# Second layernorm of an attention block in finer pieces, and the row maxima joined and scaled elsewhere

**Profiler page.** One profiled execution on the slowest core, in us unless ns is written; L12 is line 12 of the kernel. 1 busy time (PEld: TensorE's weight loads), 2 busy tenths in 40 slices (PEclk: granted clock), 3 DMA queues, 4 the chain that ended last, 5 costly groups with the idle time before them and its releaser, 6 DMA issues.

```text
span 2057.5 us, 40076 instructions
## 1 busy us (share of the span) xinstructions
PE 1781.8 (87%) x14812; PEld 1025.6 (50%) x14812; DVE 1504.7 (73%) x2123; ACT 1117.4 (54%) x1696; POOL 1010.6 (49%) x717
## 2 busy tenths in 40 slices
PE   7885999999998999999899999989998779781069
PEld 6773444544554455455455545545554357440058
DVE  5674677787778777877877776787778556797876
ACT  1322666656565655666566566556556424896700
POOL 0041766666666666666666666666666500231000
PEclk9997999999999999999999999999999989996579
DMA  8341000001000100100010011001001000234533
GB/s 288 126 157 37 8 20 14 19 15 40 14 21 14 40 16 18 33 21 20 15 40 14 17 30 27 16 17 41 14 16 31 28 13 0 114 148 153 181 98 122
DMA packets 68492, 105.78 MB, mean 51 GB/s; under 512 B 11249, under 2 KB 51825, under 8 KB 68337
## 3 DMA queue, kind: packets, MB, share of 16 engines
q1 hardware_dynamic: 56224, 85.43, 13.1%
q10 hardware_dynamic: 10704, 12.99, 1.8%
q0 software_dynamic: 1408, 5.24, 0.8%
HBM read 51.52 MB, written 31.46 MB: 40 GB/s over the span
## 4 chain that ended last, share of the span: by engine, by line
PE 60%; issue 16%; DVE 10%; ACT 9%; POOL 4%; SPq 0%; ACTq 0%; DMA 0%; DVEq 0%; POOLq 0%
PE ps L548 14%; PE ps L562 13%; PE ps L504 10%; PE ps L591 5%; ACT probs L756 4%; PE ps L582 4%; PE ps L688 4%; PE ps L525 4%; POOL psum_p L421 3%; PE ps L450 2%; DVE nmax L1052 2%; PE ps L573 2%; ACT gq L869 2%; ACT ubuf L851 1%; DVE inv L1066 1%
## 5 line engine op out<-in xcount | busy, mean ns | idle before, releaser
L756 ACT ACTIVATE probs<-ps,sc 128x640 f32<-128x640 f32 x640 | 508.7, 795 | 543.1 <-PE ps L548 542.9
L421 POOL TENSOR_TENSOR psum_p<-psum_p,probs 128x640 f32<-128x640 f32 x384 | 594.8, 1549 | 267.6 <-ACT probs L756 252.8
L1052 DVE TENSOR_REDUCE nmax<-ps 128x2 f32<-128x640 f32 x640 | 521.6, 815 | 193.3 <-PE ps L525 185.1
L562 PE MATMUL ps<-probs,v_part 128*64 128x320 f32 x2560 | 421.7, 451 | 0.0
L421 POOL TENSOR_TENSOR psum_p<-probs 128x640 f32<-128x640 f32 x128 | 197.2, 1540 | 227.8 <-ACT probs L756 227.8
L562 PEld LDWEIGHTS ps<-probs,v_part 128*64 128x64 f32 x2560 | 156.9, 137 | 164.7 <-issue 82.8
L525 PE MATMUL ps<-KH,QH 64*128 64x320 f16 x1280 | 195.3, 301 | 50.2 <-DVE nmax L1052 49.2
L548 PE MATMUL ps<-QH,KL 64*128 64x320 f16 x1280 | 192.9, 297 | 0.0
L548 PE MATMUL ps<-QH,dk_hi 64*128 64x320 f16 x1024 | 159.7, 308 | 18.2 <-ACT probs L756 13.8
L688 PE MATMUL ps<-down_hi,oh 128*128 128x256 f16 x240 | 66.7, 278 | 112.3 <-DVE ol L1284 112.3
L548 PEld LDWEIGHTS ps<-QH,dk_hi 64*128 64x128 f16 x1024 | 49.8, 93 | 221.7 <-ACT probs L756 111.5
(11 more groups left out here) (187 smaller groups left out, 3450.7 us busy)
## 6 DMA issues: line engine op xcount, KB each, us to landing
inv_all<-inv SPq DMA_DIRECT2D x504, 40.0 KB, 1.9
xbuf<-x_t SPq DMA_DIRECT2D x32, 512.0 KB, 3.3
u_scratch<-ubuf SPq DMA_DIRECT2D x48, 320.0 KB, 2.2
uin<-u_scratch SPq DMA_DIRECT2D x30, 512.0 KB, 4.4
h_scratch<-h_all POOLq DMA_DIRECT2D x8, 640.0 KB, 3.9
h<-h_scratch SPq DMA_DIRECT2D x8, 640.0 KB, 4.4
h_scratch<-h SPq DMA_DIRECT2D x8, 640.0 KB, 3.5
hin<-h_scratch SPq DMA_DIRECT2D x10, 512.0 KB, 5.0
```

The lines of the kernel that those rows point to most:

```text
L421: pool.tensor_tensor(dst, src, probs[:, N % RING, :, :], ALU.add).then_inc(sum_done, 1)
L562: last = mm(av[64 * h:64 * h + 64, :], v_part[S // 2 % 2][:, j, c:c + 64], probs[:, N % RING, h, :], start=j == 0, stop=j == TT - 1)
L756: fn(probs[:, N % RING, :, :], score, ACT.Exp, scale=S_SCORE).then_inc(prob_ready, 1)
L1052: v.tensor_reduce(nmax[:, half, 2 * t:2 * t + 2], peak, op=ALU.max, axis=AX.X, negate=True).then_inc(top_free, 1)
```

**Starting point.**

- time, median of 3 runs: 2048.65 us (2044.47 to 2053.27)
- profiled execution: its time / its span: 2059.19 us / 2057.5 us
- busy PE / DVE / ACT / POOL: 1781.8 (87%) / 1504.7 (73%) / 1117.4 (54%) / 1010.6 us (49%)
- chain that ended last: PE 60%, issue 16%, DVE 10%, ACT 9%, POOL 4%

**Task.**

```
h = einsum('bhid,oi,od->bho', x, weighted_sum, weight)     # x: (8, 512, 256, 4)
h = concatenate([h, txt], axis=1)                          # (8, 640, 256)
h = h + attention(layernorm(h))                            # 16 heads of 64, softmax over 640 keys
h = h + ffn(layernorm(h))                                  # quantised: 768 wide, 4-bit weights, 16-bit activations
```

**Change tried.** The two halves of a maximum are written side by side (`nmax` has a new last axis, and one buffer for even and one for odd slots), and one `tensor_reduce` with min along that axis joins them, in place of a `tensor_tensor` of two tiles. The scaling into `nm_cols` is done by ScalarE, after the first exponential of part 4 and before `save_half`, in place of VectorE. The second layernorm's pieces run in slots 2 to 6, cut finer; the O jobs for the first four pairs go from slots 7 and 0 to slots 7, 0 and 1, the L jobs to slots 5 to 7, and the store and load of h one slot later.

```
-        nmax = place("nmax", [128, 2, 2 * TT], F32)
+        nmax = place("nmax", [128, 2, 2 * TT, 2], F32)
...
-                use = {(1, 3): ("O", b - 1, 1, 0), (1, 4): ("O", b - 1, 1, 1), (2, 0): ("O", b - 1, 1, 2), (2, 3): ("O", b - 1, 1, 3),
-                       (3, 0): ("O", b - 1, 1, 4), (5, 0): ("L", b - 1, 0), (5, 3): ("L", b - 1, 1), (5, 4): ("L", b - 1, 2),
-                       (6, 0): ("L", b - 1, 3), (6, 3): ("L", b - 1, 4), (7, 0): ("O", b, 0, 0), (7, 3): ("O", b, 0, 1),
-                       (7, 4): ("O", b, 0, 2), (0, 0): ("O", b - 1, 0, 3), (0, 3): ("O", b - 1, 0, 4)}.get((s, p))
+                use = {(1, 4): ("O", b - 1, 1, 0), (2, 0): ("O", b - 1, 1, 1), (2, 3): ("O", b - 1, 1, 2), (3, 0): ("O", b - 1, 1, 3),
+                       (3, 3): ("O", b - 1, 1, 4), (5, 4): ("L", b - 1, 0), (6, 0): ("L", b - 1, 1), (6, 3): ("L", b - 1, 2),
+                       (7, 0): ("L", b - 1, 3), (7, 3): ("L", b - 1, 4), (7, 4): ("O", b, 0, 0), (0, 0): ("O", b - 1, 0, 1),
+                       (0, 3): ("O", b - 1, 0, 2), (1, 0): ("O", b - 1, 0, 3), (1, 3): ("O", b - 1, 0, 4)}.get((s, p))
...
-                if s == 4 and b:
+                if s == 5 and b:
                     store_h(b - 1)
                     load_h(b)
...
+            def to_unit(S):
+                act.wait_ge(nmax_joined, S + 1)
+                if S:
+                    act.wait_ge(proj_full, n_proj["row", S - 1] + 1)
+                dst = nm_cols[:, :, :].rearrange("p t (h c) -> p t h c", h=2)[:, :, :, 0]
+                fn(dst, nmax_all[:, :].rearrange("p (t h) -> p t h", h=2), ACT.Copy, scale=1.0 / M_UNIT).then_inc(nm_ready, 1)
...
                     exponentials(N)
                     if p == 1 and S:
                         save_half(2 * S - 1)
+                    if p == 4 and S + 1 < SLOTS:
+                        to_unit(S + 1)
                     if p == 4:
                         save_half(2 * S)
...
-                v.tensor_reduce(nmax[:, half, 2 * t:2 * t + 2], peak, op=ALU.max, axis=AX.X, negate=True).then_inc(top_free, 1)
-
-            def to_unit(S):
+                v.tensor_reduce(nmax[:, S % 2, 2 * t:2 * t + 2, half], peak, op=ALU.max, axis=AX.X, negate=True).then_inc(top_free, 1)
+
+            def join_halves(S):
                 dve.wait_ge(top_free, n_top(S, 9) + 1)
-                v.tensor_tensor(nmax_all[:, :], nmax[:, 0, :], nmax[:, 1, :], ALU.min).then_inc(nmax_joined, 1)
-                dve.wait_ge(nmax_joined, S + 1)
                 if S:
-                    dve.wait_ge(proj_full, n_proj["row", S - 1] + 1)
-                dst = nm_cols[:, :, :].rearrange("p t (h c) -> p t h c", h=2)[:, :, :, 0]
-                v.tensor_scalar(dst, nmax_all[:, :].rearrange("p (t h) -> p t h", h=2), 1.0 / M_UNIT, None, ALU.mult).then_inc(nm_ready, 1)
+                    dve.wait_ge(nm_ready, S)
+                v.tensor_reduce(nmax_all[:, :], nmax[:, S % 2, :, :], op=ALU.min, axis=AX.X).then_inc(nmax_joined, 1)
...
             def second_norm(b, s, p):
 
-                if (s, p) in ((1, 4), (2, 0), (2, 3), (3, 0), (3, 1)):
-                    moments2(b, ((1, 4), (2, 0), (2, 3), (3, 0), (3, 1)).index((s, p)))
-                if (s, p) == (3, 1):
+                tiles = ((2, 0), (2, 3), (3, 0), (3, 1), (3, 4))
+                if (s, p) in tiles:
+                    moments2(b, tiles.index((s, p)))
+                if (s, p) == (4, 0):
                     row_moments(link2[b])
-                if (s, p) == (3, 2):
-                    first_step(link2[b])
-                if (s, p) == (3, 4):
-                    next_steps(link2[b])
-                if s == 4 and p < 3:
-                    normalise2(b, ((0, 1), (2,), (3, 4))[p])
+                if (s, p) == (4, 1):
+                    first_guess(link2[b])
+                if (s, p) == (4, 2):
+                    first_step_half(link2[b])
                 if (s, p) == (4, 4):
+                    first_step_rest(link2[b])
+                if (s, p) in ((5, 0), (5, 1)):
+                    next_step(link2[b])
+                if s == 5 and p >= 2:
+                    normalise2(b, ((0, 1), (2,), (3, 4))[p - 2])
+                if (s, p) == (6, 1):
                     maximum2(b)
```

More of the change, by code:

```diff
@@ L277, in build @@
         PROJ_USES += [("inv", SLOTS - 1)]
-        SMALL_USES += [("O", B - 1, 0, 3), ("O", B - 1, 0, 4), ("sum", SLOTS - 1)]
+        SMALL_USES += [("O", B - 1, 0, i) for i in range(1, TT)] + [("sum", SLOTS - 1)]
         SMALL_USES += [("O", B - 1, 1, i) for i in range(TT)] + [("L", B - 1, i) for i in range(TT)]
@@ L642, in _ @@
                 pe_slot(S)
-            small_fill(("O", B - 1, 0, 3))
+            small_fill(("O", B - 1, 0, 1))
             for u in (7, 8, 9):
                 attend(10 * SLOTS - 10 + u)
-            small_fill(("O", B - 1, 0, 4))
+            for i in range(2, TT):
+                small_fill(("O", B - 1, 0, i))
             small_fill(("sum", SLOTS - 1))
@@ L838, in _ @@
                         delta_high(0)
+            to_unit(0)
             move_rows(0)
@@ L971, in row_moments, with first_guess @@
                 link(v.tensor_scalar(u, bn2[:, :, 1], LN_EPS, None, ALU.add))
+            def first_guess(link):
                 link(v.tensor_scalar(t.bitcast(U32), u.bitcast(U32), 1, None, ALU.logical_shift_right))
@@ L975, in row_moments, with first_step_half, first_step_rest, next_step @@
                 link(v.tensor_scalar(y.bitcast(I32), t.bitcast(I32), -1.0, 1597463007.0, ALU.mult, ALU.add))
-            def first_step(link):
+            def first_step_half(link):
                 link(v.tensor_tensor(t, y, y, ALU.mult))
                 link(v.tensor_tensor(t, t, vh, ALU.mult))
+            def first_step_rest(link):
                 link(v.tensor_scalar(t, t, -1.0, 1.5, ALU.mult, ALU.add))
                 link(v.tensor_tensor(y, y, t, ALU.mult))
[L983 to L987, removed]
+            def next_step(link):
+                link(v.tensor_tensor(t, y, y, ALU.mult))
+                link(v.tensor_tensor(t, t, vh, ALU.mult))
+                link(v.scalar_tensor_tensor(y, t, 1.5, y, ALU.subtract, ALU.mult))
+            def finish_stats(link):
+                row_moments(link)
+                first_guess(link)
+                first_step_half(link)
+                first_step_rest(link)
+                next_step(link)
+                next_step(link)
                 assert link.n == NORM
@@ L995, in row_stats @@
                 dve.wait_ge(norm_chain, NORM * n + 1)
-                row_moments(link)
-                first_step(link)
-                next_steps(link)
+                finish_stats(link)
             def normalise(dst, src, ready, tiles=range(TT)):
@@ L1050, in maximum @@
                 t, half = divmod(i, 2)
+                if i == 0 and S >= 2:
+                    dve.wait_ge(nmax_joined, S - 1)
                 dve.wait_ge(top_full, n_top(S, i) + 1)
-                v.tensor_reduce(nmax[:, half, 2 * t:2 * t + 2], peak, op=ALU.max, axis=AX.X, negate=True).then_inc(top_free, 1)
-            def to_unit(S):
+                v.tensor_reduce(nmax[:, S % 2, 2 * t:2 * t + 2, half], peak, op=ALU.max, axis=AX.X, negate=True).then_inc(top_free, 1)
+            def join_halves(S):
                 dve.wait_ge(top_free, n_top(S, 9) + 1)
-                v.tensor_tensor(nmax_all[:, :], nmax[:, 0, :], nmax[:, 1, :], ALU.min).then_inc(nmax_joined, 1)
-                dve.wait_ge(nmax_joined, S + 1)
                 if S:
-                    dve.wait_ge(proj_full, n_proj["row", S - 1] + 1)
-                dst = nm_cols[:, :, :].rearrange("p t (h c) -> p t h c", h=2)[:, :, :, 0]
-                v.tensor_scalar(dst, nmax_all[:, :].rearrange("p (t h) -> p t h", h=2), 1.0 / M_UNIT, None, ALU.mult).then_inc(nm_ready, 1)
+                    dve.wait_ge(nm_ready, S)
+                v.tensor_reduce(nmax_all[:, :], nmax[:, S % 2, :, :], op=ALU.min, axis=AX.X).then_inc(nmax_joined, 1)
             def invert_sums(S):
@@ L1144, in dve_slot @@
                     if p == 3 and S + 1 < SLOTS:
-                        to_unit(S + 1)
+                        join_halves(S + 1)
                     if b:
@@ L1154, in _ @@
                 if S == 0:
-                    to_unit(0)
+                    join_halves(0)
             dve.wait_ge(h_stored, 16 * B)
@@ L1159, in _ @@
             o_low(SLOTS - 2)
-            for i in (3, 4):
+            for i in range(1, TT):
                 add_output(B - 1, 0, i)
@@ L1169, in _ @@
             moments2(B - 1, TT - 1)
-            row_moments(link2[B - 1])
-            first_step(link2[B - 1])
-            next_steps(link2[B - 1])
+            finish_stats(link2[B - 1])
             normalise2(B - 1, range(TT))
```

**Outcome.** The kernel needs nearly the same time, 0.41% less.

The changed kernel takes 2041.22 us (median of 14 runs, 2035.54 to 2047.94) against 2048.92 us for the kernel before (14 runs, 2043.91 to 2057.90). The ratio is 0.9959, with a 95% interval of 0.9945 to 0.9973: faster by 0.41%.

What follows compares the result with a forecast made beforehand. The prediction took TensorE to bound the attention slots, with few waits. Its terms, 24 us gained on waits less 10 us for scaling on ScalarE and 1 us in the tail, net 13 us, gave 2035 us, range 2019 to 2048.

Steps and rivals of the forecast that it cites:

- the middle class: Whole kernel: time within 0.5% of the kernel before, chance 0.31, between faster (0.58) and slower (0.11) by over 0.5%.
- 3.4 us of 5.4 us gained per batch: Layernorm's slots: TensorE's waits for the maxima, 5.4 us a batch, shrink by 3.4 us; over seven batches 24 us gained.
- the 2 us that were to stay: Layernorm's slots: 2 us of each batch's 5.4 us of waits remain, with slots 4 and 5 nearly full on VectorE.
- about 20 us in each of slots 4 and 5: Slots 4 and 5: VectorE has about 20 us of work in slots of about 20 us, so nearly full.
- Every slot gives VectorE back about 1.1 us.: Every slot: join from 1.17 to 0.2 us and 0.19 us scaling dropped free VectorE; helps only where TensorE waits.
- The scaling on ScalarE costs 16 x 0.6 = 10 us: Slots 3 and 5: scaling behind part 4's exponential starts the next score tile 0.6 us later, 16 times, 10 us lost.
- The rival forecast of 2062 us: Every slot: scaled maxima late, 63 x 0.6 = 38 us lost against 24 us; slower by over 0.5% had 0.11.
- The tail, 1 us: Tail: two more O jobs run one by one there, about 1 us lost.

**Why the prediction was right in its sign and range, and wrong in its terms.**

The forecast was 2035 us, from 2019 to 2048, the sum of 24 us gained on TensorE's waits, 10 us lost on ScalarE and 1 us lost in the tail. Measured were 2041.2 us after 2048.9 us. The range held the time, and that was luck: no term had its size, and the largest gain was in no term. The likeliest outcome, faster by over 0.5% (0.58), did not come; 0.41% lies in the middle class (0.31).

**The main cause.** The kernel is faster by the new schedule, and most of that is TensorE's clock. With the new schedule alone, join and scaling as before, the kernel took 2043.0 us, 5.9 us less (ratio 0.9975, 0.9955 to 0.9995); with the new join alone it took 2047.7 us, ratio 1.0000. In the kernel before, TensorE waited five times in slots 3 and 4 of each batch for VectorE to empty the one tile of the maxima; the last and longest of these waits, 1.82 us, came while VectorE ran six links of the second layernorm's chain in one piece. In five of seven batches the clock fell from 2.4 to 1.2 GHz behind that wait; such a batch took 181.5 us, one without the fall 180.0 us, so 5 x 1.5 = 7.5 us. After the change the waits are about as many, but the longest is 1.2 us, the clock stays at 2.4 GHz in the six whole batches measured, and they take 179.5 or 179.6 us. A run of its own tested this: with matmuls that nobody needs put into those waits, the kernel before kept its clock in the trace, a batch with 42 matmuls more took 179.9 us, and the median fell by 4.3 us (ratio 0.9986, 0.9972 to 0.9999) with the maxima as late as ever. The Trainium skill says in "TensorE: Matmul & The Clock Gate", Part 1, that a gate sets the clock by how busy the engine has recently been; by that rule, the filled waits should keep the clock, and the trace agrees (1.00 in all six batches). The executions that were not profiled point the same way: the mean granted clock rose from 0.9543 (29 executions of the kernel before) to 0.9584 (14 of the changed kernel), and among the 29 an execution was 1.8 us shorter for every 0.001, which makes an estimated 7 us of the 7.7 us (these clocks cover the feed-forward stage too). The profile before showed the granted clock at 0.952 on the whole, and the prediction did not look where it fell.

**"3.4 us of 5.4 us gained per batch", 24 us.** Measured: 37.6 to 30.6 us of waits for the maxima, 1.0 us a batch; 4.4 us stayed. The step that failed is the 2 us that were to stay. No row gave them, and the work was taken as about 20 us in each of slots 4 and 5: VectorE was busy 17.1 us in slot 4 and 22.3 us in slot 5. What GpSimd does to the pieces in their new places was not counted. A normalise piece took 0.60 us in its old place and 1.12 us in the new one, and links of the chain that need 0.16 us took 0.8 to 1.3 us, because VectorE waited for an addition of GpSimd that was running (1.55 us each, eight in a slot). With those additions cut to one column the waits for the maxima fell from 30.6 to 0.7 us, and the time from 2041.2 to 2004.8 us. The Trainium skill has the rule in "SBUF — State Buffer", section "SBUF: two separate sides": GpSimd and those VectorE operations that read two SBUF inputs (or run in a two-port mode) share a pair of ports, and whoever starts first keeps it for the whole instruction. The trace agrees: a join with two inputs started 0.59 us into an addition and ended with it, and the reduce with one input took 174 or 175 ns all 64 times. The scaling and the normalise pieces were held as well; no run here shows in which mode they ran.

**"Every slot gives VectorE back about 1.1 us."** It does not. The join's 1.17 us held 1.0 us of that wait (the first join, before any addition, took 0.17 us), and a wait for GpSimd does not vanish with the operation that stood in it: with the new join alone, 57.9 us came off the join and 56.0 us went onto the scaling (0.19 to 0.98 us) and the product `o_norm` (1.60 to 1.77 us).

**"The scaling on ScalarE costs 16 x 0.6 = 10 us."** The mechanism was there, the size was not. In slot 3 the row's matmuls waited 0.98 instead of 0.36 us, as forecast, but in slot 5 they waited 0.61 instead of 0.74 us: those waits rose by 3.2 us in all. And the other side was left out. Put back on VectorE the scaling is held by GpSimd, 0.99 us, and the waits for the maxima rise from 30.6 to 36.7 us; that kernel took 2044.7 us, no less than the changed one. So ScalarE is no worse a place. The rival forecast of 2062 us, with a loss in every slot, did not come: TensorE waited for the scaled maxima 15 times, as before.

**The tail, 1 us.** From the first exponential of the last slot to the end of the last reduction of the second layernorm it is 50.9 us before and 53.5 us after: 2.6 us, for two more O jobs there.

**What stays open.** How the measured 7.7 us split. The trace of one execution gives 7.5 us to the clock; a batch with an undisturbed clock is 0.5 us shorter besides (180.0 to 179.5 us), and the last batch and the tail take about as much back, so that 6.9 us are left at the end of the second layernorm. How often the clock falls in executions that were not profiled is known only by their mean clock, and why it held behind two of the seven waits of 1.82 us is not known. Whether that long wait alone lets it fall, or the four before it have a part, was not tested in the kernel before; with the scaling back on VectorE it fell once, behind a single wait of 1.92 us. The new schedule also moved O and L jobs and the store and load of h; their part in the gain was not tested.

**What to carry to other kernels.**

Before an operation's duration is carried to another place in the order, look at what ran on GpSimd while it ran: one short operation with two durations (0.17 and 1.4 us) is waiting, and making it cheaper only hands the wait to the next one. Where TensorE sets the time, a wait can cost more than its length, as the clock may fall behind it (here 1.5 us for a wait of 1.82 us), so look for windows with a granted clock below 1.00, and split the work that causes the longest wait, or shorten what holds it. An engine with slack took a tiny operation here at no loss that could be measured, though it comes a little later there.

**What the runs showed of the hardware that was not expected.**

- TensorE's clock fell to 1.2 GHz in a stage where it was over 80% busy. In three kernels it fell behind 11 of 16 waits of 1.8 to 1.9 us and behind no shorter one between 300 and 1600 us; one of the 11 had no other wait for the maxima within 20 us ahead of it. A slot with a fall was 25.3 us long with a granted clock of 0.93; with matmuls in the waits the clock stayed at 2.4 GHz.
- VectorE's multiplication of 128 x 5 numbers by a half took 0.17 us or 1.44 us, and a product of two 128 x 640 tiles 0.82 us or 1.88 us, by what GpSimd was doing. A reduce with one input, 128 x 20 to 128 x 10, took 0.17 us every time.
- The hold works the other way too, by the changed kernel's timeline: an addition on GpSimd that takes 1.55 us took 2.08 us when VectorE had just started an operation of 0.87 us on two SBUF tiles.

```profile
1048.54 0.87 DVE L1101 SCALAR_TENSOR_TENSOR o_lo<-o_norm,b_scaled,o_hi 128x640 f16<-128x640 f32 x1
...
1048.73 2.08 POOL L421 TENSOR_TENSOR psum_p<-probs 128x640 f32<-128x640 f32 x1 [0.99 <-ACT probs L757]
```
